# Queries ahead of keys and values in the quantised projection stage of a decoder layer

### What is the reference?

```python
def _weight_quant(w):
    scale = 1.0 / jnp.clip(jnp.mean(jnp.abs(w)), 1e-05, None)
    return jnp.clip(jnp.round(w * scale), -1.0, 1.0) / scale
def _act_quant(x):
    scale = QB / jnp.clip(jnp.max(jnp.abs(x), axis=-1, keepdims=True), 1e-05, None)
    return jnp.clip(jnp.round(x * scale), -QB - 1, QB) / scale
def _bitlinear(x, w):
    return jnp.einsum('...i,oi->...o', _act_quant(x), _weight_quant(w))
normed = _layernorm(layernorm(x), ln_w, ln_b)
q = _rope(heads(_bitlinear(normed, Wq)))   # Wq 1024 x 1024
k = _rope(heads(_bitlinear(normed, Wk)))   # Wk 256 x 1024
v = heads(_bitlinear(normed, Wv))          # Wv 256 x 1024
```

### Which lines change?

Wq is loaded ahead of wv and wk, and is summed, quantised, projected and rotated ahead of them. GpSimd quantises two units of Wq instead of three, and brings no weight to f16: VectorE ends every weight with two operations, the first into f16. The queries have four PSUM banks and buffers of their own for both parts of the rotation; the keys take the banks of the transposes. The filler matmuls ahead of the query units are f16 on ones, and the last 24 follow the keys' projection. The key split is done in two halves, the low part on VectorE.

```diff
-        psQ = [psT[0][:], psT[1][:], psX[:], psA[:, 0]]
-        GUESS_K, TOTAL_V, TOTAL_K, TOTAL_Q, GUESS_O = range(5)
...
-        SCALED_ON_POOL = (3, 5, 7)
-        LIMITED_ON_ACT = (3, 6)
-        LIMITED_ON_DVE = (7,)
-        LIMITED_ON_POOL = tuple(u for u in range(UNITS_Q) if u not in LIMITED_ON_ACT + LIMITED_ON_DVE)
+        SCALED_ON_POOL = (3, 6)
...
             sp.dma_start(nat_k[:], a["wk_nat"].rearrange("(p j) n -> p j n", p=P)).then_inc(nat_k_in, 16)
+            for k in range(KC):
+                sp.dma_start(raw_q[:, k, :], a["wqT"][:, k * D:(k + 1) * D]).then_inc(raw_q_in[k], 16)
             sp.dma_start(raw_v[:], a["wvT"].rearrange("p (k n) -> p k n", k=KC)).then_inc(raw_v_in, 16)
             sp.dma_start(raw_k[:], a["wkT"].rearrange("p (k n) -> p k n", k=KC)).then_inc(raw_k_in, 16)
-            for k in range(KC):
-                sp.dma_start(raw_q[:, k, :], a["wqT"][:, k * D:(k + 1) * D]).then_inc(raw_q_in[k], 16)
             nat = a["wo_nat"].rearrange("(p j) n -> p j n", p=P)
...
-            pe.wait_ge(summed_v, 1)
-            total(TOTAL_V, [wsum[:, 0:1]])
             pe.wait_ge(summed_k, 1)
             total(TOTAL_K, [wsum[:, 1:2]])
             for t in range(QT):
                 transpose_act(t)
             keep_warm(pe, WARM_KEYS, psX[:, 0:2 * P], ones[:].bitcast(F16)[:, 0:P], ones[:].bitcast(F16))
...
             pe.wait_ge(summed_q, SUMS_ACT)
             pe.wait_ge(summed_last, 1)
             total(TOTAL_Q, [wpart[:, i:i + 1] for i in range(SUMS_ACT + 1)])
...
             for t in range(QT, NT):
                 transpose_act(t)
+            keep_warm(pe, WARM_QUERIES, psX[:, 0:2 * P], ones[:].bitcast(F16)[:, 0:P], ones[:].bitcast(F16))
             pe.wait_ge(ln_read, 1)
-            for t in range(QT, NT):
-                project_kv(t)
-            keep_warm(pe, WARM_QUERIES, psX[:], Wt[:, 0, 0:P], Wt[:, 0, 0:S])
+            pe.wait_ge(t_free, 2 * QT)
             for u in range(UNITS_Q):
                 n, kp = divmod(u, KP)
...
+                if u == TOTAL_V_UNIT:
+                    pe.wait_ge(summed_v, 1)
+                    total(TOTAL_V, [wsum[:, 0:1]])
+                pe.wait_ge(limited[WQ], u + 1)
                 for k in (2 * kp, 2 * kp + 1):
                     for t in range(QT):
                         mm = pe.matmul(psQ[2 * n + t], aT[:, k, t * P:(t + 1) * P],
...
                             mm.then_inc(q_full, 1)
             pe.wait_ge(guessed_o, 1)
             total(GUESS_O, [wsum_o[:, 0:1]])
-            pe.wait_ge(cos_done, 1)
-            keep_warm(pe, WARM_PROJECT, psT[0][:], Wt[:, 0, 0:P], Wt[:, 0, 0:S])
+            pe.wait_ge(limited[WV], 1)
+            pe.wait_ge(limited[WK], 1)
+            pe.wait_ge(t_free, 2 * NT)
+            for t in range(NT):
+                if t == NT - 1:
+                    pe.wait_ge(cos_done, 1)
+                for k in range(KC):
+                    mm = pe.matmul(psK[t], aT[:, k, t * P:(t + 1) * P], Wt[:, k, 0:2 * KV], start=(k == 0), stop=(k == KC - 1))
+                mm.then_inc(kv_full, 1)
+            pe.wait_ge(cos_done, QT)
+            keep_warm(pe, WARM_PROJECT, psQ[1], Wt[:, 0, 0:P], Wt[:, 0, 0:S])
...
             add_pair(nat_k[:], wguess[:]).then_inc(guessed_k, 1)
-            act.wait_ge(raw_v_in, 16)
             act.wait_ge(guessed_k, 1)
-            add_pair(raw_v[:], wsum[:, 0:1]).then_inc(summed_v, 1)
+            sum_wq(0)
+            sum_wq(1)
             act.wait_ge(nat_k_round, ROWS_K)
-            act.wait_ge(summed_v, 1)
+            act.wait_ge(summed_q, 2)
             add_pair(nat_k[:], wsum[:, 1:2]).then_inc(summed_k, 1)
-            for i in range(3):
-                sum_wq(i)
+            act.wait_ge(summed_k, 1)
+            sum_wq(2)
             lay_act(0)
             sum_wq(3)
             lay_act(1)
             act.wait_ge(scaled[WQ], 1)
...
+            scale_unit(0)
+            scale_unit(1)
+            lay_act(2)
+            scale_unit(2)
+            lay_act(3)
+            scale_unit(4)
+            act.wait_ge(raw_v_in, 16)
+            act.wait_ge(summed_q, SUMS_ACT)
+            add_pair(raw_v[:], wsum[:, 0:1]).then_inc(summed_v, 1)
+            scale_unit(5)
+            scale_unit(7)
+            act.wait_ge(nat_o_in[0], 16)
+            act.wait_ge(summed_v, 1)
+            act.activation(junk[:, 0, :], nat_o[0], ACT.Abs, accum_out=wsum_o[:, 0:1]).then_inc(guessed_o, 1)
+            queries_high(0)
+            queries_high(1)
             for t in range(NT):
                 values_high(t)
...
+                if t == 1:
+                    queries_high(2)
+            queries_high(3)
+            keys_high(0)
+            keys_high(1)
...
-            pool.wait_ge(raw_v_in, 16)
-            divide(WV, raw_v[:])
+            for t in range(NT):
+                to_integers(t)
+            pool.wait_ge(scaled[WQ], 1)
+            for u in SCALED_ON_POOL:
+                scale_unit(u)
             pool.wait_ge(raw_k_in, 16)
             divide(WK, raw_k[:])
...
+            divide(WV, raw_v[:])
+            turn_queries(0)
+            turn_queries(1)
+            queries_low(0)
+            turn_queries(2)
+            turn_queries(3)
+            turn_keys(0)
+            turn_keys(1)
+            queries_low(2)
+            turn_keys(2)
+            turn_keys(3)
...
-            def clip(n, w):
-                return dve.tensor_scalar(w, w, MAGIC + 1, MAGIC - 1, ALU.min, ALU.max).then_inc(clipped[n], 1)
-            def clip_unit(u):
+            def limit(n, w, dst, use=0):
+                dve.tensor_scalar(dst, w, MAGIC, 1.0, ALU.subtract, ALU.min).then_inc(clipped[n], 1)
+                dve.wait_ge(clipped[n], use + 1)
+                dve.tensor_scalar(dst, dst, -1.0, None, ALU.max).then_inc(limited[n], 1)
+            def limit_unit(u):
                 if u in SCALED_ON_POOL:
                     dve.wait_ge(rounded_pool, SCALED_ON_POOL.index(u) + 1)
                 else:
                     dve.wait_ge(rounded_act, u - sum(v < u for v in SCALED_ON_POOL) + 1)
-                clip(WQ, unit_in(u))
-                if u in LIMITED_ON_DVE:
-                    dve.wait_ge(clipped[WQ], u + 1)
-                    dve.tensor_scalar(unit_out(u), unit_in(u), MAGIC, None, ALU.subtract).then_inc(limited_dve, 1)
+                limit(WQ, unit_in(u), unit_out(u), u)
             def turn(src, width, scale, t, buf, at):
...
+            def turn_queries(i):
+                buf, at = turn_half(i)
+                dve.wait_ge(q_full, i + 1)
+                turn(psQ[i], S, sx_q[:, i % QT:i % QT + 1], i % QT, buf, at.start).then_inc(cos_done, 1)
+            def queries_low(i):
+                dve.wait_ge(hi_done, i + 1)
+                lower, whole, upper = query_parts(i)
+                dve.tensor_tensor(lower, whole, upper, ALU.subtract)
+            def keys_low(i):
+                own = key_tiles(i)
+                dve.wait_ge(k_hi, i + 1)
+                k_ = headsK[:, own].rearrange("p t g c -> p (t g) c")
+                src = turn_c[:, 0].rearrange("p (t g d) -> p t g d", t=NT, g=G)[:, own].rearrange("p t g d -> p (t g) d")
+                dve.tensor_tensor(k_[:, :, 2 * DH:], src, k_[:, :, 0:DH], ALU.subtract)
...
-            scale_of(WV, TOTAL_V, D * KV)
             largest(0)
             scale_of(WK, TOTAL_K, D * KV)
             largest(1)
             token_scales(0)
-            dve.wait_ge(rounded[WV], 1)
-            clip(WV, raw_v[:])
-            dve.wait_ge(rounded[WK], 1)
-            clip(WK, raw_k[:])
             largest(2)
-            largest(3)
+            dve.wait_ge(raw_q_in[KC - 1], 16)
+            dve.tensor_reduce(wpart[:, SUMS_ACT:], raw_q[:, KC - 1, :], AX.X, ALU.add, apply_absolute_value=True).then_inc(summed_last, 1)
+            add_bias(3)
+            scale_of(WQ, TOTAL_Q, D * D)
+            ch.link(dve.tensor_reduce(am[:, 3:4], y[3], AX.X, ALU.max, apply_absolute_value=True))
             token_scales(1)
-            dve.wait_ge(scaled[WK], 1)
+            dve.wait_ge(scaled[WQ], 1)
+            ch.link(dve.tensor_scalar(sx_q[:], sx[:, 0:QT], wm[:, WQ:WQ + 1], DH**-0.5 / SHRINK, ALU.mult, ALU.mult))
             ch.link(dve.tensor_scalar(sx_k[:], sx[:], wm[:, WK:WK + 1], 1.0 / SHRINK, ALU.mult, ALU.mult))
             dve.wait_ge(angles_in, 32)
...
+            for u in range(TOTAL_V_UNIT):
+                limit_unit(u)
+            turn_queries(0)
+            limit_unit(6)
+            scale_of(WV, TOTAL_V, D * KV)
+            turn_queries(1)
+            limit_unit(7)
+            dve.wait_ge(rounded[WK], 1)
+            limit(WK, raw_k[:], Wt[:, :, 0:KV])
+            turn_queries(2)
+            dve.wait_ge(rounded[WV], 1)
+            limit(WV, raw_v[:], Wt[:, :, KV:2 * KV])
+            turn_queries(3)
+            dve.wait_ge(totalled, GUESS_O + 1)
+            dve.wait_ge(pos_o_in, 16)
+            spacing(dve, ch, step_o[:], pos_o[:], guess[:], psW[:, GUESS_O:GUESS_O + 1], D * P)
```

(102 more changed lines are left out.)

### Where does the old version spend its time?

One profiled execution on the slowest core, in us unless ns is written; L12 is line 12 of the kernel. 1 busy time (PEld: TensorE's weight loads), 2 busy tenths in 40 slices (PEclk: granted clock), 3 DMA queues, 4 the chain that ended last, 5 costly groups with the idle time before them and its releaser, 6 DMA issues. The chain is left out here.

```text
span 287.4 us, 5064 instructions; the slowest of 8 cores (282.2 to 287.4 us)
## 1 busy us (share of the span) xinstructions
PE 221.7 (77%) x1969; PEld 138.0 (48%) x1969; DVE 216.0 (75%) x439; ACT 157.4 (55%) x243; POOL 127.7 (44%) x101
## 2 busy tenths in 40 slices
PE   6301279977477577899988895898998989978985
PEld 2001266433233235566665574344687856654561
DVE  0649973699887898996999878567884386595674
ACT  0385655835446897955987682312895563331230
POOL 0002874949202264894899888000009996000000
PEclk9999999999687957975999897799999999999999
DMA  6999997000098122033133400000798000000003
GB/s 126 297 343 292 301 295 261 17 0 0 22 282 288 70 73 77 7 108 102 34 129 78 145 2 2 0 2 0 216 351 314 2 0 2 0 0 2 1 2 146
DMA packets 12380, 31.54 MB, mean 110 GB/s; under 512 B 5186, under 2 KB 5314, under 8 KB 11716
## 3 DMA queue, kind: packets, MB, share of 16 engines
q1 hardware_dynamic: 11008, 31.07, 34.7%
q10 hardware_dynamic: 1348, 0.14, 0.4%
HBM read 30.14 MB, written 1.05 MB: 109 GB/s over the span
## 5 line engine op out<-in xcount | busy, mean ns | idle before, releaser
L1116 POOL TENSOR_TENSOR a_lo<-a_pt 128x512 f16<-128x512 f32 x41 | 51.0, 1261 | 36.1 <-ACT a_pt L1044 35.9
L1135 DVE TENSOR_REDUCE a_nm<-a_psM 128x1 f16<-128x512 f32 x60 | 39.6, 683 | 4.4 <-PE a_psM L894 4.4
L1044 ACT ACTIVATE a_pt<-a_psS 128x512 f32<-128x512 f32 x64 | 36.7, 595 | 11.2 <-PE a_psS L921 10.6
L921 PE MATMUL a_psS<-a_st 97*128 97x512 f16 x64 | 27.9, 436 | 4.1 <-ACT a_pt L1044 3.9
L894 PE MATMUL a_psM<-a_st 96*128 96x512 f16 x60 | 25.9, 448 | 5.6 <-DVE a_nm L1135 5.4
L934 PE MATMUL a_psO<-heads,a_pt 128*128 128x33 f16 x256 | 26.8, 184 | 3.5 <-POOL a_lo L1116 2.1
L934 PEld LDWEIGHTS a_psO<-heads,a_pt 128*128 128x128 bf16 x256 | 22.7, 101 | 8.6 <-issue 3.8
L936 PE MATMUL a_psO<-heads,a_lo 128*128 128x33 f16 x256 | 26.1, 181 | 0.0
L935 PE MATMUL a_psO<-heads,a_pt 128*128 128x32 f16 x256 | 26.1, 181 | 0.0
L935 PEld LDWEIGHTS a_psO<-heads,a_pt 128*128 128x128 bf16 x256 | 21.9, 102 | 6.3 <-issue 2.7
L1598 POOL TENSOR_SCALAR b_raw<-b_raw 128x1024 f32<-128x1024 f32 x8 | 8.5, 1064 | 36.6 <-ACT Wo L1562 36.6
(11 more groups left out here) (286 smaller groups left out, 655.7 us busy)
## 6 DMA issues: line engine op xcount, KB each, us to landing
p_raw_q<-wqT SPq DMA_DIRECT2D x8, 512.0 KB, 23.1
a_raw<-woT SPq DMA_DIRECT2D x8, 512.0 KB, 3.6
b_raw<-wout SPq DMA_DIRECT2D x8, 512.0 KB, 8.4
xt<-x SPq DMA_DIRECT2D x4, 512.0 KB, 9.5
Wo<-wo_nat SPq DMA_DIRECT2D x4, 512.0 KB, 25.0
a_raw<-wq SPq DMA_DIRECT2D x4, 512.0 KB, 6.5
b_raw<-wq SPq DMA_DIRECT2D x4, 512.0 KB, 8.0
p_nat_k<-wk_nat SPq DMA_DIRECT2D x1, 1024.0 KB, 12.7
```

What stands on the lines that cost most here:

```text
L921: pe.matmul(psS[step % 2][:], st[0:97, g % ST_RING, 0, c * P:(c + 1) * P], st[0:97, g % ST_RING, 1 + pr, :], start=True, stop=True).then_i ...
L1044: act.activation(pt[:, h % 3, c, :], psS[step % 2][:], ACT.Exp).then_inc(s_free, 1)
L1116: ins = pool.tensor_tensor(lo[:, h % 3, c, :], pt[:, h % 3, c, :], pt_hi[h % 3][:, c, :], ALU.subtract)
L1135: dve.tensor_reduce(nm[:, g % 2, t, pr:pr + 1], bank_of(w)[0][:], AX.X, ALU.max, negate=True).then_inc(m_free, 1)
```

### What were the times without the change?

| what | us |
|---|---|
| median of 3 runs | 290.23 |
| lowest, highest | 289.44, 290.67 |
| the profiled execution, its own time | 289.18 |
| the profiled execution, span of the slowest core | 287.4 |
| granted TensorE clock of the cores, as a share | 0.923 to 0.958 |

### Faster or slower?

Slower: a run takes 2.8% more time than it did.

The changed kernel takes 298.5 us (median of four runs, 297.4 to 300.8), against 290.2 us before: a ratio of 1.028, 95% interval 1.024 to 1.033. Times and ratios are of the fast executions, without those in which cores ran at a lowered clock throughout. The forecast was 293.2 us, 289.8 to 297.0: slower was right, and about a third of the size.

What follows compares the result with a forecast made beforehand. VectorE was taken to set the first stage's end, with attention waiting for its last low-part subtraction. The stage ends 4.2 us later and the hand-over returns 1.2: 290.2 + 4.2 - 1.2 = 293.2 us, range 289.8 to 297.0.

Steps and rivals of the forecast that it cites:

- The early gain: Ahead of attention: Wq lands some 7 us sooner, but its scale comes at about 44.0 us instead of 45.1, 1.1 us gained.
- The passes: VectorE's quantising: a 0.7 us subtract-and-min plus a 0.35 us max replace each Wq unit's clip; with both 2048-wide weights, about +3.0 us.
- the key subtraction: First stage, VectorE: the two halves of the key subtraction add 1.4 us.
- the maximum: First stage, VectorE: the maximum of the last tile now follows Wq's scale, adding 1.2 us.
- the changed waits: First stage: VectorE waits about 4 us in two places for ScalarE, where before it waited 5.1 us in all.
- the walk between them: Walking through the first stage's gains and losses, the forecast put its end at about 79.9 us, 4.2 us later.
- The waits for ScalarE: Among Wq's units: VectorE waits about 4 us in two places for ScalarE, which sums wv between units 4 and 5.
- The keys' rotation at the end: End of first stage: the rotation, about 6.5 us, stands last, behind wv's limit, four projections and a GpSimd addition.
- The gain at the hand-over: Start of attention: the 24 fillers after the keys' projection reach into the hand-over and spare TensorE's low clock, about 1.2 us.

### Why the direction was right and the size wrong

**The main cause.** The kernel became 8.2 us slower because wk's and wv's quantising, with what belongs to it, moved behind Wq's scale, into a stretch in which VectorE has hardly any slack. With wk and wv loaded, summed and quantised ahead of Wq again, and all else of the change kept, the kernel took 294.0 us: 5.3 of the 8.2 us came back by the ratios of the timed runs (1.028 and 1.010), and the stretch from Wq's scale to the attention stage fell from 43.0 to 32.4 us (31.1 before). The change has a second part, the ending of every weight with two VectorE passes. With that undone, in the new order, the kernel took 299.6 us; with the two passes put into the old order, 291.6 us, a loss of 1.1 us (ratio 1.000 to 1.008). So the order is the main cause, and the second passes are dear only in it: left out of every weight there, they gave back 6.2 us. Of the 3.0 us that did not come back with the weights, 1.2 us are a later end of the stage, and the rest stays unexplained: it lies behind the stage, and no experiment was made on it.

**What makes up the 10.6 us between 43.0 and 32.4.** It is VectorE's work: busy 39.7 us of the stretch in the changed kernel and 28.6 us with the weights ahead again, 11.1 us less, at 0.6 us more idle time (medians of the cores). VectorE's four passes over wk and wv are 6.6 us of it (2.3, 1.5, 1.2 and 1.6), the last tile's maximum and its scales 1.7 us, and the passes over Wq's units 2.7 us, as they fall from 14.3 to 11.6 us with GpSimd's multiplications of wk and wv gone from beside them. ScalarE's sum of wv, between units 4 and 5, takes 2.1 us, but VectorE did not wait for it in the changed kernel. Only the quantising was tried by itself: with those passes and GpSimd's multiplications of both weights cut to a column, the stretch fell by 5.1 us. The rest is read from the timeline, and the order of the loads was not moved alone.

**The early gain** was forecast as 1.1 us, as the scale still waits for transposes and fillers. It was 2.7 us by the median of the cores. The kernel did better here than forecast, which does not explain the miss.

**The passes: the step that failed.** The prediction had 0.7 and 0.35 us for a unit and about +3.0 us for all units and both weights. That prices the passes as if GpSimd never stood in their way, and counts only what is added: that wk's and wv's clips also move behind the scale is in no term. VectorE spent 21.0 us on quantising, against 11.5 before: +9.5 us, and +12.8 us behind Wq's scale, as 3.3 us of clips had stood ahead of it. Where GpSimd is idle, the passes take 0.68 and 0.43 us for a unit, 1.2 and 0.7 us for wk: 12.7 us in all. The other 8.3 us are read as waits for GpSimd within the instructions. A timeline of the changed kernel shows such waits (core 0):

```profile
48.84 2.65 POOL L484 TENSOR_SCALAR p_raw_k<-p_raw_k,wr 128x2048 f32<-128x2048 f32 x1
49.06 0.68 DVE L578 TENSOR_SCALAR p_Wt<-p_raw_q 128x1024 f16<-128x1024 f32 x1
...
49.77 2.00 DVE L580 TENSOR_SCALAR p_Wt<-p_Wt 128x1024 f16<-128x1024 f16 x1
...
52.40 0.43 DVE L580 TENSOR_SCALAR p_Wt<-p_Wt 128x1024 f16<-128x1024 f16 x1
```

GpSimd's multiplication of wk takes 2.65 us, where it takes 1.97 us alone: longer by 0.68 us, the length of the VectorE pass that lies inside it. VectorE's next pass, 0.43 us alone, is booked with 2.00 us and ends at 51.77, just behind GpSimd's 51.49. So one seems to wait until the other's instruction is over. It is clearest where a pass is short: with wk's passes cut to 8 columns, one that takes 0.17 us alone began at 59.72 us, 0.25 us into a GpSimd addition, and ended at 60.86 us, 0.05 us behind that addition. The Trainium skill, "SBUF — State Buffer", section "SBUF: two separate sides", says that the port pair that VectorE and GpSimd share is an exclusive lock for the whole instruction. The trace agrees in the lengths: 2.65 us is 1.97 and 0.68, and the short pass took 1.14 us. The start of a record does not show who holds the pair: the multiplication's is at 48.84 us, while an earlier VectorE pass runs until 49.14, and the pass of 0.68 us, which begins at 49.06, was not held up. The row of the kernel before that could have warned was the one f16 pass over unit 7, which took 1.41 us with a GpSimd pass beside it, where 0.68 us is its length alone.

**But not all of those 8.3 us counted.** Up to unit 5 ScalarE's chain (five multiplications, the copies of two transposed tiles, the sum of wv) is about as late as VectorE: with GpSimd's multiplications of units 3 and 6, wk and wv cut to a column, VectorE waited 2.5 us for ScalarE instead and only 1.6 us came back, which is not clear of noise. Behind unit 5 they count: there unit 7, wk and wv took 9.3 us, and undisturbed they would take 4.9. The stretch was forecast as 35.9 us (44.0 to 79.9), 4.8 us more than before, and was 11.9 us more. In VectorE's time, the 11.9 us are 14.6 us more work (39.7 against 25.1 us busy) and 2.6 us less idle time (3.3 against 5.9). Of the work, the passes are 12.8 us and the last tile's maximum with its scales 1.7 us, where the forecast had 3.0 and 1.2. Leaving out the second pass of every weight gave 6.2 us back, nearly what that pass takes from unit 5 on (5.4 us) and not the 10.6 us that it takes in all.

**The forecast's sum** does not follow from its terms. The early gain, the passes, the key subtraction, the maximum and the changed waits add up to 3.4 us, and to 9.9 us with the 6.5 us named for the keys' rotation, where 4.2 us was forecast and 8.6 us measured. That the direction came out right does not bear out the walk between them.

**The waits for ScalarE** were forecast as about 4 us, and for the units they were nil in the changed kernel: its longer passes had made VectorE just as late as ScalarE. They came back, as 3.4 us, when the second pass was left out.

**The keys' rotation at the end** was named as a loss of about 6.5 us, and costs less than the weights: with only the weights put back ahead, the keys' projection and rotation still come last, and the stretch is 32.4 us, against 29.8 us with the old order throughout and the same two passes: 2.6 us for this and all else that still differs. The first projections run at a low clock: the granted TensorE clock was 0.67 of 2.4 GHz in the mean between 55 and 76 us on core 0, so partly at 1.2 GHz, with pauses of up to 5.9 us, and 16 matmuls took 5.3 us, not 3.6. VectorE waited 1.4 us in the keys' rotation. What the low clock costs was not tried by itself; with the weights ahead again these matmuls took 5.2 us just the same.

**The gain at the hand-over**, forecast as 1.2 us because TensorE enters attention warm, did not come: attention to the end took 210.6 us, 210.8 before, in one execution of each. TensorE was indeed warm, with transposes of 0.39 us where they took 0.63. But VectorE opens the stage with work of its own. The timeline of the changed kernel, then of the kernel before:

```profile
84.59 1.76 DVE L1111 MEMSET a_st<- 1x2048 f16 x1 [0.48 <-issue]
...
86.39 1.53 DVE L153 TENSOR_SCALAR Wo<-Wo,step_o 128x1024 f32<-128x1024 f32 x2
...
87.84 1.28 DVE L1116 TENSOR_REDUCE a_nm<-a_psM 128x1 f16<-128x512 f32 x2
```

```profile
76.54 1.76 DVE L1130 MEMSET a_st<- 1x2048 f16 x1 [0.48 <-issue]
...
78.33 1.54 DVE L153 TENSOR_SCALAR Wo<-Wo,step_o 128x1024 f32<-128x1024 f32 x2
...
79.79 1.28 DVE L1135 TENSOR_REDUCE a_nm<-a_psM 128x1 f16<-128x512 f32 x2
```

A clearing and two roundings stand ahead of the first maximum, which starts 3.8 us into the stage in both kernels. Whatever TensorE gains there, VectorE does not take up.

**The sum.** Forecast: 290.2 + 4.2 - 1.2 = 293.2 us. Measured: the stage ends 8.6 us later, the rest takes 0.2 us less (medians of the cores in the profiled executions), and the timed difference is 8.2 us.

### What carries over to other kernels?

Ahead of a scale that waits for other engines, VectorE had slack (4.6 us idle just before it in the changed kernel); behind it there was hardly any. Moving work from the first place to the second costs up to its whole length, however much sooner the scale comes (here 2.7 us sooner, and 10.6 us longer behind it for what moved). So ask of each moved operation whether the place it leaves was idle time. And cost VectorE's passes by a row in which GpSimd ran beside them, not by their undisturbed size.

### What did the runs show of the hardware that was not expected?

- A VectorE pass over 128 x 8 elements took 0.17 us alone and 1.14 to 1.25 us beside a GpSimd operation of 1.3 us: cutting the columns of such a pass saves little where GpSimd is busy. Scalar-tensor operations out of PSUM, which rotate the queries, took 0.73 to 0.75 and 0.47 to 0.48 us with and without GpSimd beside them.
- GpSimd is delayed as well: its multiplication of 128 x 2048 elements took 2.65 us in place of 1.97 with one VectorE pass of 0.68 us inside.
